# Making the first layer's head one round ahead in a four-layer image pipeline

## The edit

The head of L0 (features, sums of squares, norms, pooled nodes and the unit vectors) becomes a layer "H" of its own, which runs one round ahead of the rest of L0: in a round that does the scores of image b it makes the head of image b+1. Its features go to the 48 upper rows of L3's hidden array `l3h`, and the next image to rows 64 to 111 of the same array, after L3's projection has read it; its matmuls use bank 1 of PSUM, which L3 used until then. Sums of squares of all nine units gather in one set of 35 columns, so that norms are clamped, inverted and rooted once for all units instead of once for each. The unit vectors of the next image overwrite those of this one strip by strip, between the strips of the tail, in the tail's PSUM bank, once the scores of the tiles of that strip are done. GpSimd copies the features to `cat` at the start of a round. There is one more round, at the start, with only the head in it; the last round with scores has no head. All four order strings are new.

```diff
+NORMS = N // COLS + POOLED // COLS
 STREAMS = {
+    "A": ("L0", counted(("begin", 1))),
-    "H": ("L0", counted(("hx", STRIPS))),
-    "U": ("L0", counted(("sums", UNITS))),
-    "V": ("L0", counted(("unit", UNITS))),
-    "P": ("L0", counted(("pooled", 1))),
+    "H": ("H", [x for i in range(STRIPS) for x in (("hx", i), ("sums", i))] + [
+        ("sums", STRIPS), ("sums", STRIPS + 1), ("norms", 0), ("pooled", 0)]),
-    "T": ("L0", counted(("tail", TAIL_STEPS * STRIPS))),
+    "T": ("L0", [x for item in ITEMS for x in steps_of_item(*item)]),
...
+ITEMS = [(kind, i) for s in range(STRIPS - 1) for kind, i in (("tail", s), ("unit", s))] + [
+    ("unit", i) for i in range(STRIPS - 1, UNITS)] + [("tail", STRIPS - 1)]
...
 ORDER, PE before and after (the starts of the strings)
-        "eae2He2UebHaeHbeVaV2HUeUbVaVUbUVaHVb2UaP2VUbVa2gSbaSbagSbpSMarSbarSMbarSbMarSbarSpMrbTarSTMb2TaSTbMT"
+        "eSaebeaSebeaSMebeaSbaSbMabaSMbabMaSTbpTSMa2TbaTSbMaTbaTSMb2gaSgbMrprSraSrMbraSrbMraSbHaMS2Hb2HaSMp2Hb"
 ORDER, DVE before and after (the starts of the strings)
-        "cefHfH2fU2fUfhfhf4hfhfhfHfh4fHf3hVhVhfhfUHfUfhfhfh3fH2VU6fhUhVhfhfVHhf4h2U2VUgV13K3g5KGq2Ks6KGs6Ks3K"
+        "ce6K9fKhKhKhKhKhGhKhKhKhKhKhKhKhKhKhKhGhKhKfhKhfhKhfhGhKhfhKhfKfKfKfGKf2KfKfKfKfKfKfGq3TfKfKf3KfKfKG"
...
             between(1)
-            steps_of("L0", 0)
+            steps_of("H", -1)
             between(2)
-            steps_of("L0 L1 L2", 1)
+            steps_of("L0 H", 0)
             between(3)
-            with eng.Fori(0, IMAGES - 2) as b:
-                steps_of("L0 L1 L2 L3", b + 2)
-                between(b + 4)
+            steps_of("L0 H L1 L2", 1)
+            between(4)
+            with eng.Fori(0, IMAGES - 3) as b:
+                steps_of("L0 H L1 L2 L3", b + 2)
+                between(b + 5)
+            steps_of("L0 L1 L2 L3", IMAGES - 1)
+            between(IMAGES + 2)
             steps_of("L1 L2 L3", IMAGES)
...
 GpSimd
             def l0():
+                pool.tensor_copy(cat[0:C, :], feat).then_inc(S["cat_copied"], 1)
                 for t in range(TILES):
...
 TensorE
+                pe.matmul(bk[1][0:C, 0:SW], W[64:64 + C, a:z], xnext[:, strip(i)], start=True, stop=True).then_inc(
+                    S["hx_summed"], 1)
...
             def l0_unit(i):
-                pe.wait_ge(S["n_left"], i + 1)
-                pe.wait_ge(S["n_root"], i + 1)
+                n = unit(i)[0]
+                kind, ahead = item_ahead("unit", i)
+                if kind == "tail" and l0_runs[0]:
+                    pe.wait_ge(S["f2_out"], ahead + 1)
+                if i >= 1:
+                    pe.wait_ge(S["unit_ready"], i)
+                    pe.wait_ge(S["row_ready"], i)
+                pe.wait_ge(S["lifted"], 2 * i + 2)
...
             def l0_scores(t):
-                if t == 0:
-                    pe.wait_ge(S["row_ready"], UNITS)
-                    pe.wait_ge(S["unit_ready"], UNITS)
-                    pe.wait_ge(S["yt_ready"], 1)
-                else:
+                if t >= 1:
                     pe.wait_ge(S["topk"], TOP_STEPS * (t - 1) + 1)
...
 ScalarE
-                act.activation(lift[i % 2][:, :, 0:C], each(norm[i % 2]), ACT.Sqrt).then_inc(S["n_root"], 1)
+            def l0_norms(_):
+                act.wait_ge(S["n_clamped"], 1)
+                act.activation(left[:, :], bk[1][0:COLS, SW:SW + NORMS], ACT.Relu, scale=-1.0 / TINY,
+                               bias=ones[0:COLS, 0:1]).then_inc(S["n_left"], 1)
+                act.wait_ge(S["n_rec"], 1)
+                act.activation(norm[:, :], norm[:, :], ACT.Sqrt).then_inc(S["n_root"], 1)
...
+            def l0_lift(i):
...
+                act.activation(lift[:, 0:m, 0:C], norm[:, at].unsqueeze(2).to_broadcast([COLS, m, C]),
+                               ACT.Copy).then_inc(S["lifted"], 1)
+                act.activation(lift[:, 0:m, 64], left[:, at], ACT.Copy).then_inc(S["lifted"], 1)
```

More of the change, by code:

```diff
@@ L104, in counted, with steps_of_item @@
     return [(name, i) for name, count in parts for i in range(count)]
+ITEMS = [(kind, i) for s in range(STRIPS - 1) for kind, i in (("tail", s), ("unit", s))] + [
+    ("unit", i) for i in range(STRIPS - 1, UNITS)] + [("tail", STRIPS - 1)]
+def steps_of_item(kind, i):
+    return [("lift", i), ("unit", i)] if kind == "unit" else [("tail", TAIL_STEPS * i + j) for j in range(TAIL_STEPS)]
 STREAMS = {
+    "A": ("L0", counted(("begin", 1))),
     "c": ("L1", counted(("copy", 1))),
-    "H": ("L0", counted(("hx", STRIPS))),
-    "U": ("L0", counted(("sums", UNITS))),
-    "V": ("L0", counted(("unit", UNITS))),
-    "P": ("L0", counted(("pooled", 1))),
+    "H": ("H", [x for i in range(STRIPS) for x in (("hx", i), ("sums", i))] + [
+        ("sums", STRIPS), ("sums", STRIPS + 1), ("norms", 0), ("pooled", 0)]),
     "S": ("L0", counted(("scores", TILES))),
@@ L159, in order_of, with layer_of @@
+def layer_of(letter, name):
+    return "H" if name in ("lift", "unit") else STREAMS[letter][0]
 def order_of(engine, does):
@@ L167, in order_of @@
         for _ in range(int(count or 1)):
-            order.append((STREAMS[part][0], *next(streams[part])))
+            name, i = next(streams[part])
+            order.append((layer_of(part, name), name, i))
         count = ""
@@ L217, in program @@
         sq = [sb(f"squares{i}", [C, SW]) for i in range(2)]
-        norm = [sb(f"norms{i}", [COLS, PER]) for i in range(2)]
+        norm = sb("norms", [COLS, NORMS])
+        left = sb("norms_left", [COLS, NORMS])
         wnorm = sb("window_norms", [COLS, PER])
-        lift = [sb(f"norm_columns{i}", [COLS, PER, 65]) for i in range(2)]
+        lift = sb("norm_columns", [COLS, PER, 65])
+        wlift = sb("window_norm_columns", [COLS, PER, 65])
         yhalf = [sb(f"pool_rows{i}", [C, ROWS, SIDE // 2]) for i in range(2)]
@@ L325, in unit, with passed, item_ahead @@
             if i < STRIPS:
-                return SW, sq[i % 2], cat[0:C, strip(i)], xaug, strip(i), 96
+                return SW, feat[:, strip(i)], xaug, strip(i), 96
             a, z = (i - STRIPS) * SW, min(POOLED, (i - STRIPS + 1) * SW)
-            return z - a, ysq[:, a:z], yr[:, a:z], yaug, slice(a, z), 64
+            return z - a, yr[:, a:z], yaug, slice(a, z), 64
         def each(norms):
-            return norms[:, :].unsqueeze(2).to_broadcast([COLS, PER, C])
-        def unit_bank(i):
-            return (psT, psU)[i % 2]
+            return norms.unsqueeze(2).to_broadcast([COLS, PER, C])
+        def passed(i):
+            return min(TILES, -(-(i + 1) * SW // TILE))
+        def item_ahead(kind, i):
+            return ITEMS[ITEMS.index((kind, i)) - 1] if (kind, i) != ITEMS[0] else (None, 0)
         def windowed(ap):
@@ L389, in _, with begin @@
             sp.dma_start(V[:, :], vectors).then_inc(S["params_landed"], 16)
+            def begin(_):
+                sp.dma_start(ytab.rearrange("(j p) c -> p j c", p=COLS), yt[:, :, :]).then_inc(
+                    S["ytab_stored"], 16)
+                for i in range(REL_SLOTS):
+                    position(i)
+                if l1_runs[0]:
+                    sp.wait_ge(S["x1_copied"], 1)
+                sp.dma_start(xin, x[l0_image[0]].rearrange("c h w -> c (h w)")).then_inc(S["x_landed"], 16)
             def features(t):
                 if t == 0:
[L393 to L397, removed]
+                    if l3_runs[0]:
+                        sp.wait_ge(S["y_summed"], STRIPS)
+                    sp.dma_start(xnext, x[l0_image[0] + 1].rearrange("c h w -> c (h w)")).then_inc(
+                        S["next_landed"], 16)
             def position(t):
@@ L437, in next_round @@
                 sp.sem_inc(S["go"], 1)
-            rounds(sp, "SP", {"hx": features, "pooled": pooled, "topk": topk, "l2_index": l2_index}, next_round)
+            rounds(sp, "SP", {"begin": begin, "hx": features, "topk": topk, "l2_index": l2_index}, next_round)
             sp.wait_ge(S["arrived"], 4)
@@ L472, in _ @@
             leave(pool, 3)
-            with pool.Fori(0, IMAGES - 2) as b:
-                l0()
-                leave(pool, b + 4)
+            l0()
+            leave(pool, 4)
+            with pool.Fori(0, IMAGES - 3) as b:
+                l0()
+                leave(pool, b + 5)
+            l0()
             leave(pool, IMAGES + 2)
+            leave(pool, IMAGES + 3)
             pool.drain().then_inc(S["arrived"], 1)
@@ L482, in l0_features @@
                 if i == 0:
[L483 to L487, removed]
-            def l0_sums(i):
[L490 to L495, removed]
+                    pe.wait_ge(S["next_landed"], 16)
+                    if l3_runs[0]:
+                        pe.wait_ge(S["y_pre"], STRIPS)
+                a, z = W_AT["g1"]
+                pe.matmul(bk[1][0:C, 0:SW], W[64:64 + C, a:z], xnext[:, strip(i)], start=True, stop=True).then_inc(
+                    S["hx_summed"], 1)
+            def l0_sums(i):
+                n = unit(i)[0]
```

(77 more changed lines are left out.)

83 lines of the change are left out of this document (32 added, 51 removed).

## What the kernel has to compute

```python
hx = bn(conv1x1(x, g_fc1_w, g_fc1_b), ...)                      # features
y = hx.reshape(b, c, h // R, R, w // R, R).mean(axis=(3, 5))    # pooled nodes, 784 of them
xf = hx.reshape(b, c, n); yf = y.reshape(b, c, NR)
xn = xf / jnp.maximum(norm(xf, axis=1), 1e-12)
yn = yf / jnp.maximum(norm(yf, axis=1), 1e-12)
dist = x_sq - 2.0 * jnp.einsum('bcn,bcm->bnm', xn, yn) + y_sq + rel_pos
_, nn_idx = jax.lax.top_k(-dist, K)                             # K = 9
x_j = jax.vmap(lambda feat, idx: feat[:, idx])(yf, nn_idx)
msg = jnp.max(x_j - xf[:, :, :, None], axis=-1)
g = bn(conv1x1(gelu(bn(conv1x1(stack(xf, msg), gc_w, gc_b))), g_fc2_w, g_fc2_b))
score_map = g + shortcut
return bn(conv1x1(gelu(bn(conv1x1(score_map)))), ...) + score_map
```

## Where the time went without the edit

| | us |
|---|---|
| median of 3 runs | 6795.93 |
| lowest and highest | 6786.29, 6845.16 |
| profiled execution | 6800.45 |
| its span in the trace | 6798.7 |
| TensorE busy | 5932.2 (87%) |
| VectorE busy | 5385.5 (79%) |
| ScalarE busy | 3824.5 (56%) |
| GpSimd busy | 3463.2 (51%) |
| granted TensorE clock, mean | 0.854 |

### Profiler output for the unedited kernel

The page is one execution under the profiler, slowest core; times in us unless marked ns, Lnnn a source line. Parts: engine busy times, 40 slices in busy tenths (PEclk is TensorE's granted clock), DMA queues, the critical chain, the costliest instruction groups (busy, mean ns, idle before and its releaser), DMA issues.

```text
span 6798.7 us, 77196 instructions
## 1 busy us (share of the span) xinstructions
PE 5932.2 (87%) x22784; PEld 2880.7 (42%) x22784; DVE 5385.5 (79%) x12238; ACT 3824.5 (56%) x6713; POOL 3463.2 (51%) x3609
## 2 busy tenths in 40 slices
PE   3569898998989899898998989899898989989885
PEld 2134344444434444443544444344444444444342
DVE  6638889787988979788897878888797887879826
ACT  1124746657465665746566574656656465665645
POOL 1737557272754727375472736547273663727400
PEclk8569898888989889898988889898897988888887
DMA  1212223131322313132231312213131222313100
GB/s 37 55 22 70 43 54 56 40 67 27 75 45 50 59 38 70 28 70 50 50 59 38 68 29 70 51 46 61 32 69 34 64 49 51 60 32 73 26 13 16
DMA packets 265179, 331.13 MB, mean 49 GB/s; under 512 B 136224, under 2 KB 199328, under 8 KB 263968
## 3 DMA queue, kind: packets, MB, share of 16 engines
q1 hardware_dynamic: 142368, 229.26, 12.4%
q0 software_dynamic: 115200, 86.93, 9.6%
q10 hardware_dynamic: 7168, 9.64, 0.5%
HBM read 312.59 MB, written 12.95 MB: 48 GB/s over the span
## 4 chain that ended last, share of the span: by engine, by line
PE 50%; DVE 15%; ACT 11%; POOL 11%; issue 8%; DMA 3%; DVEq 0%; SPq 0%; POOLq 0%; ACTq 0%
PE ps_bank L593 17%; POOL gathered_nodes L464 11%; PE ps_bank L671 6%; PE ps_scores L528 6%; ACT l_hidden_padded L876 3%; PE ps_bank L578 3%; PE ps_bank L606 2%; PE ps_l L564 2%; PE ps_l L559 2%; DVE one_hot L1145 2%; PE ps_bank L703 2%; DMA x_image<-x_dram 1%; DMA gathered_nodes<-pooled_nodes,neighbours 1%; DVE layer_space L1154 1%; DVE neighbours L1043 1%
## 5 line engine op out<-in xcount | busy, mean ns | idle before, releaser
L464 POOL DMA_INDIRECT gathered_nodes<-pooled_nodes,neighbours x3600 | 3462.2, 962 | 2917.4 <-DVE neighbours L1052 1837.5
L593 PE MATMUL ps_bank<-l_hidden_padded,l_tap_diagonals 128*128 128x392 f32 (+1 forms) x3840 | 1475.7, 536 | 9.8 <-ACT l_hidden_padded L779 8.5
L671 PE MATMUL ps_bank<-one_hot,layer_space 128*96 128x288 f32 x3136 | 1091.1, 478 | 161.8 <-ACT layer_space L855 92.9
L593 PEld LDWEIGHTS ps_bank<-l_hidden_padded,l_tap_diagonals 128*128 128x128 f32 x3840 | 754.7, 201 | 638.7 <-issue 288.9
L671 PEld LDWEIGHTS ps_bank<-one_hot,layer_space 128*96 128x96 f32 x3136 | 506.9, 183 | 699.7 <-issue 442.1
L528 PE MATMUL ps_scores<-y_unit_augmented,x_unit_augmented 97*128 97x512 f32 (+3 forms) x1600 | 686.7, 555 | 34.6 <-DVE scores L1036 29.5
L789 ACT ACTIVATE layer_space<-ps_bank,bn_shift,bn_scale 128x392 f32<-128x392 f32 (+1 forms) x320 | 220.1, 688 | 871.0 <-PE ps_bank L593 870.9
L1182 DVE SCALAR_TENSOR_TENSOR l_tap_sums<-l_hidden_padded,l_taps,l_tap_sums 128x448 f32<-128x448 f32 x896 | 580.9, 677 | 12.3
L855 ACT ACTIVATE layer_space<-ps_bank,l_shift,packed_vectors 96x288 f32<-96x288 f32 x800 | 434.6, 584 | 257.6 <-PE ps_bank L671 171.6
L1036 DVE TENSOR_TENSOR scores<-ps_scores,rel_tile 128x784 f32<-128x784 f32 (+1 forms) x400 | 387.8, 970 | 136.6 <-PE ps_scores L528 115.7
L855 ACT ACTIVATE edge_hidden<-ps_bank,l_shift,packed_vectors 96x288 f32<-96x288 f32 x768 | 415.1, 583 | 125.9 <-PE ps_bank L671 89.2
(11 more groups left out here) (186 smaller groups left out, 8916.0 us busy)
## 6 DMA issues: line engine op xcount, KB each, us to landing
rel_tile<-rel_dram SPq DMA_DIRECT2D x384, 392.0 KB
gathered_nodes<-pooled_nodes,neighbours POOLq DMA_INDIRECT x3600
x_image<-window_index_table SPq DMA_DIRECT2D x112, 288.0 KB
x_image<-window_index_table SPq DMA_DIRECT2D x112, 216.0 KB
x_image<-x_dram SPq DMA_DIRECT2D x16, 588.0 KB, 6.4
out_dram<-out_strip ACTq DMA_DIRECT2D x112, 84.0 KB, 1.9
rel_tile<-rel_dram SPq DMA_DIRECT2D x16, 196.0 KB
pooled_nodes<-pooled_by_node SPq DMA_DIRECT2D x16, 147.0 KB, 2.3
```

The costliest lines, as they stand in the source:

```text
L464: pool.indirect_dma_start(gath[t % FLIGHT][0:tile_width(t), k, :], None, ytab, bass.IndirectOffsetOnAxis(idx[0:tile_width(t), t, k:k + 1], ...
L593: last = pe.matmul(bk[2 + i % 2][:, 0:(z - a) * SIDE], diag1[:, c, m, dx, :], hp[:, c, m:m + z - a, dx:dx + SIDE], start=(m == 0 and dx == ...
L671: pe.matmul(edge_bank(q)[0:2 * C, 0:HALF * K], ba[s % 2][:, u, :], oh[e % 4][:, i * HALF:(i + 1) * HALF, :], start=True, stop=True).then_i ...
```

## A guess before measuring

The prediction took head, gathers and last tail to bound a round before, then the other engines, with TensorE busy 362 of 398 us. 6796 - 270 (15 rounds times 18) + 18 for the start gave 6544 us, between 6370 and 6730.

## On the chip

| | before | after |
|---|---|---|
| median, us | 6799.66 (4 runs) | 6517.43 (4 runs) |
| lowest and highest, us | 6786.29, 6845.16 | 6499.74, 6536.8 |
| profiled execution, and its span, us | 6800.45, 6798.7 | 6532.67, 6530.9 |

What follows compares the result with a forecast made beforehand.

Steps and rivals of the forecast that it cites:

- the chain of head, gathers and last tail, 113 + 283 us: Full round before the change: GpSimd waits 113 us for the first top-9, then gathers for about 283, filling 398 us.
- the first top-9 of a round would come soon: At round start, the first top-9 no longer waits for a head: about 15 us, GpSimd's chain falling to about 328.
- TensorE bounds the rounds next, and gives back half of its 36 us of idle time, 18 a round: Full rounds after the change: TensorE, busy 362 of 398 us, loses half its idle time, so a round takes 380.
- batching the square roots is a side matter, as ScalarE has room: Head's work: moved, not removed, except square roots done once instead of nine times on ScalarE; no separate saving given.
- the start costs 18 us: Launch start: the extra head-only round costs some 55 us, the L0-alone round falls from 362 to about 325; net 18 more.
- The slower outcome that was feared: Top-9 steps delay the fourth layer on VectorE, units share the tail's bank: round 400, about 6845 us; over 1% slower, 0.08.

## Afterwards

### Why the prediction was right in its time and wrong in several steps

The prediction was 6544 us, 6370 to 6730; measured were 6517.43 us. Point by point:

**That a full round was the chain of head, gathers and last tail, 113 + 283 us: wrong as a bound.** The sum fits the length of a round (225 gathers at the 1.27 us that were read are 286 us rather than 283), and GpSimd did gather without a pause behind its first wait. But with six gathers instead of nine, 94 us less for GpSimd, a round of the kernel before became only 5.8 us shorter (392.2 for 398.0). Something else in the old order of the steps was within 6 us as long. The chain did bound the one round in which the first layer runs alone, 66 us shorter in that run. That the first top-9 of a round would come soon was right: 45 us without a gather were forecast at the change of rounds, and 36 were measured, for 113 before.

**That TensorE bounds the rounds next, and gives back half of its 36 us of idle time, 18 a round: the size was near (22.4), the make-up was not.** TensorE's idle time fell by 8.3 us a round, and its busy time by 14.1 with the same matmuls. The prediction held the busy time fixed at 362 us. With the gathers left out, the old order of the steps had its next bound at 392 us and not at 380.

**The main cause of the outcome** is the new place of the head's steps together with the batch of their square roots, and most of the gain shows as TensorE running at its full clock for more of a round. A round became 22.4 us shorter (398.0 to 375.6), 14.1 of them busy time of TensorE; with the roots taken one by one in the new place 13.5 of the 22.4 were gone. How the new place raised the clock is read from traces and not shown by a run. The granted clock has two levels here, 1.2 and 2.4 GHz: slices read 0.50 or 1.00 or a mixture. So a stretch of T us at a clock c has 2(1 - c)T us at the low level. At the mean clocks of the 15 rounds, 0.873 before and 0.926 after, that is about 101 us a round before and 56 after. Two stretches of a round of the kernel before show it, the head's and the third layer's (busy time of TensorE, its loads, VectorE, ScalarE, GpSimd, then the clock):

```profile
2851.10:2871.10 20.00, 18.68 (x83) 11.20 (x82) 15.99 (x33) 18.51 (x32) 0.00 (x0) 0.85 0.01 1
2871.10:2891.10 20.00, 18.96 (x77) 13.47 (x76) 7.36 (x19) 12.64 (x24) 0.00 (x0) 0.66 0.04 9
...
3051.10:3071.10 20.00, 19.45 (x99) 9.74 (x97) 17.85 (x58) 15.37 (x28) 15.13 (x16) 0.91 0.38 67
3071.10:3091.10 20.00, 17.82 (x91) 9.12 (x92) 18.47 (x59) 13.99 (x25) 15.28 (x16) 0.78 0.31 53
3091.10:3111.10 20.00, 17.45 (x97) 10.17 (x97) 17.78 (x60) 14.55 (x27) 15.12 (x17) 0.84 0.22 34
```

and the same two, as far from the start of the round, of the kernel after:

```profile
2757.20:2777.20 20.00, 19.12 (x63) 9.28 (x62) 17.10 (x29) 5.80 (x13) 15.43 (x16) 1.00 0.26 60
2777.20:2797.20 20.00, 17.95 (x57) 8.51 (x55) 19.20 (x33) 8.09 (x16) 15.32 (x16) 1.00 0.24 54
...
2957.20:2977.20 20.00, 18.77 (x94) 9.13 (x93) 19.62 (x53) 19.13 (x36) 15.42 (x16) 1.00 0.32 57
2977.20:2997.20 20.00, 19.77 (x113) 10.14 (x112) 19.67 (x58) 18.42 (x36) 12.17 (x13) 1.00 0.23 42
2997.20:3017.20 20.00, 19.33 (x117) 10.15 (x116) 19.52 (x70) 16.82 (x33) 7.38 (x8) 1.00 0.26 38
```

In the first pair TensorE did the head's small matmuls (77 in 20 us at 0.66), and VectorE had nothing to do for more than half of a slice (busy 7.36 of 20). After, top-9 steps fill it from the start of the round. So fewer of them are left beside the third layer, which one sees from GpSimd: its busy time falls to 7.38 of 20 there, where it was 15.12. VectorE then seems to serve the third layer's windows sooner, and TensorE gets more matmuls per slice (113 and 117 for 91 and 97), at clock 1.00 instead of 0.78 and 0.84. The third layer's gather matmuls took 478 ns each before and 439 after, which alone is 109 us of the launch (1091.1 to 982.5); the scores' matmuls went the other way, by 49 us (686.7 to 736.0).

The round of the kernel after that these slices are from is one of its short ones. Over all full rounds the mean clock of the first 100 us is 0.81 before and 0.93 after, of the second 1.00 and 0.97, of the third 0.80 and 0.85, and of the rest 0.88 and 0.96.

Two things show that the clock counts, and not only the amount of work. Within one execution of the kernel after, rounds of the same work took 370 us at 0.95 and 388 us at 0.90, and the difference is TensorE's busy time (342 and 363 us), not its idle time (28 and 25). And with two of six depthwise matmuls left out in half of the chunks of the second layer, by estimate 14 us of TensorE a round at full clock, the mean clock of a round of the kernel after fell from 0.93 to 0.89 and TensorE's busy time by 1.9 us only. A round even became 5.9 us longer (381.5 us, the launch 6600.38), but by idle time, which rose by 7.8 us; most of it, 6.7 us, lies in the second 100 us of a round, where the matmuls were left out. Why the idle time rose by more than the busy time fell is open.

The Trainium skill, "TensorE: Matmul & The Clock Gate", Part 1, gives the two levels of the clock as 1.2 and 2.4 GHz, for an idle and a busy engine. The levels agree with the slices at 0.50 and 1.00. But busy time by the profile did not tell the level here: a round of the kernel after had two slices in a row at 20.00 of 20 busy with a clock of 0.50:

```profile
3287.20:3307.20 20.00, 20.00 (x81) 11.87 (x79) 12.95 (x24) 8.61 (x18) 15.12 (x17) 0.50 0.23 54
3307.20:3327.20 20.00, 20.00 (x84) 10.80 (x84) 11.66 (x49) 8.86 (x18) 15.12 (x17) 0.50 0.37 67
```

**That batching the square roots is a side matter, as ScalarE has room: wrong.** With the roots taken one by one again in the kernel after, it took 6713.76 us, and a round 389.1: of the 22.4 us a round 13.5 are gone, for 10.3 us more of ScalarE's busy time. In the old place the table loads of the roots cost only 3.3 us a round (6752.75 us without the roots), though ScalarE was busy 12.7 us less without them. So new place and batch are worth more together than apart: the new place with single roots gives 8.9 us (398.0 to 389.1), the loads out of the old place 3.3, place and batch 22.4. In the new place the units stand among the activations of the third layer, where ScalarE was busy 19.20 of 20 us with single roots; it had room over the whole round (241 of 400 us), but not there. The Trainium skill, "ScalarE: Activation LUTs", Table sets, advises to group activations by set; the runs agree, with 196 us of the launch by the medians and 2.6% by the ratios (0.9836 and 0.9574). The Trainium skill, "ScalarE: Activation LUTs", What ACT_TABLE_LOAD costs, gives 1283 ns for the load and about 1380 ns more to drain, 2.66 us by its figures. The load took 1.28 us here, and the activation behind it began 0.01 us later (2734.01 + 1.28, then 2735.30), so the trace shows the first part alone.

**That the start costs 18 us: too small.** It cost 56. The round with only the head took about 72 us (67 to 139) instead of 55, and the round with the first layer and the next head 347 (139 to 486) instead of 325; the end of the launch, not in the sum, took 11 us more (410.8 for 399.6). These 67 us at the edges, 49 more than the 18, took back most of the 65 us by which the rounds gained more than forecast (335 for 270). So that the forecast came within 27 us of the measured time is in part luck.

**The slower outcome that was feared**, a delayed fourth layer and units in the tail's way, did not come; even with single roots the kernel stayed below the one before (6713.76 us, ratio 0.9836).

What stays open: how the 22.4 us split between the clock and the new order. No run held the clock at one level. All four orders of steps were new, and no run had the new orders of the other layers with the head in its old block, so what the head's place gives by itself is not shown either. The gathers (5.8) and the loads (3.3) together were 8.2 us a round when taken out of the kernel before; the other 14.2 are put to the place of the head's steps and of the top-9 steps by the two traces, not by a run of its own.

### What to carry to other kernels

A chain whose parts add up to the length of a round need not bound it: shorten its longest part in a run before counting on it, since another one can be nearly as long, here within 6 us of 398. When work is moved to fill idle time, count the local room of every engine at the new place, with the table loads that the move brings, and batch what needs a table of its own. Where TensorE is nearly full, read the granted clock by slices: in the new order the same 22784 matmuls kept TensorE busy 2.7% less here (5772.5 for 5932.2 us), and leaving matmuls out made the kernel slower. Where the clock reads high in a stretch, compare the time of one matmul there with the same shape elsewhere.

### What the runs showed of the hardware that was not expected

Taking 640 of 22784 matmuls out of the kernel after made the launch 83 us longer (6600.38 for 6517.43), with the mean clock of the rounds at 0.89 for 0.93. Rounds of one execution with the same instructions spread from 368 to 388 us in the kernel after, in step with a clock of 0.95 to 0.90. And TensorE ran at half clock for 40 us on end while the profile showed it busy all of that time.
